# An expert stage of twelve rounds, four of them with three expert units, in a graph and mixture-of-experts kernel

**Profile.** One profiled execution on the slowest core, in us unless ns is written; L12 is line 12 of the kernel. 1 busy time (PEld: TensorE's weight loads), 2 busy tenths in 40 slices (PEclk: granted clock), 3 DMA queues, 4 the chain that ended last, 5 costly groups with the idle time before them and its releaser, 6 DMA issues.

```text
span 321.8 us, 7386 instructions
## 1 busy us (share of the span) xinstructions
PE 310.0 (96%) x2009; PEld 171.8 (53%) x2010; DVE 218.6 (68%) x823; ACT 200.5 (62%) x547; POOL 68.2 (21%) x67
## 2 busy tenths in 40 slices
PE   7999999999999999989999999999999999999992
PEld 3556666665665765677777773433333333333330
DVE  4999999999989995165646777366855444444441
ACT  3988797797797797744345445595455555555520
POOL 1120000000000000860000012007586444333312
PEclk9999999999999999999999999999999999999997
DMA  7950089600000000096042058805455223111200
GB/s 223 342 171 0 2 288 390 235 0 0 0 0 0 0 1 2 2 343 245 35 151 81 33 165 237 318 3 163 134 168 149 89 85 99 55 65 51 65 21 7
DMA packets 16922, 35.54 MB, mean 110 GB/s; under 512 B 1798, under 2 KB 2602, under 8 KB 16894
## 3 DMA queue, kind: packets, MB, share of 16 engines
q1 hardware_dynamic: 11694, 21.77, 19.4%
q0 software_dynamic: 3616, 10.61, 11.0%
q10 hardware_dynamic: 1584, 2.84, 2.4%
HBM read 30.01 MB, written 6.30 MB: 113 GB/s over the span
## 4 chain that ended last, share of the span: by engine, by line
PE 79%; DVE 6%; issue 2%; DMA 1%; POOL 0%; ACT 0%; POOLq 0%; DVEq 0%; ACTq 0%
PE bankB L1607 14%; PE bankA L1488 14%; PE bankA L1607 14%; PE bankA L1425 9%; PE bankB L1450 8%; PE bankC L1469 8%; DVE ring L915 3%; PE bankC L1645 3%; PE bankT L1598 2%; PE bankT L1515 1%; PE bankR L1408 1%; PE bankR L1523 1%; DMA mid<-node_rows,node_i 1%; PE bankA L1719 1%; DVE ring L913 1%
## 5 line engine op out<-in xcount | busy, mean ns | idle before, releaser
L915 DVE TENSOR_SCALAR ring<-tabs,lists 128x280 bf16<-128x280 f16 x330 | 79.2, 284 | 1.1
L602 ACT ACTIVATE ring<-tabs,lane_half 128x128 bf16<-128x128 f16 x208 | 65.8, 395 | 0.1
L1488 PE MATMUL bankA<-beta,lhs 128*128 128x512 f32 x200 | 54.0, 409 | 0.0
L1425 PE MATMUL bankA<-ring 128*128 128x280 bf16 (+27 forms) x603 | 46.3, 228 | 0.4 <-DVE ring L915 0.3
L1609 PE MATMUL bankA<-w2x,part 128*64 128x512 f32 x96 | 43.4, 593 | 0.0
L1607 PE MATMUL bankA<-w2x,part 128*64 x96 | 43.4, 593 | 0.0
L1425 PEld LDWEIGHTS bankA<-ring 128*128 128x128 bf16 x603 | 40.2, 97 | 3.6 <-DVE ring L915 0.9
L1488 PEld LDWEIGHTS bankA<-beta,lhs 128*128 128x128 f32 x200 | 35.4, 189 | 6.6 <-issue 0.2
L753 ACT COPY w2x<-w_sb 128x2048 f32 x13 | 24.8, 1907 | 21.0 <-PE bankB L1609 16.0
L1450 PE MATMUL bankB<-w_graph,xT 128*128 128x512 f32 x80 | 37.0, 605 | 0.0
L744 ACT ACTIVATE part<-bankC,b1T 128x64 f32<-128x64 f32 x96 | 21.2, 328 | 25.3 <-PE bankC L1645 24.4
(11 more groups left out here) (234 smaller groups left out, 480.7 us busy)
## 6 DMA issues: line engine op xcount, KB each, us to landing
w_sb<-in_L_ffn_W SPq DMA_DIRECT2D x8, 1024.0 KB, 9.8
w2x<-in_L_ffn_W SPq DMA_DIRECT2D x8, 1024.0 KB, 11.9
node_rows<-w2x ACTq DMA_DIRECT2D x10, 257.0 KB, 3.3
w2x<-in_x SPq DMA_DIRECT2D x9, 256.0 KB, 7.9
w_graph<-in_L_gnn_wn SPq DMA_DIRECT2D x4, 256.0 KB, 4.8
w_graph<-in_L_gnn_wc SPq DMA_DIRECT2D x1, 1024.0 KB, 7.7
tabs<-tables POOLq DMA_DIRECT2D x1, 380.0 KB, 6.7
bias_b<-in_L_gnn_bias POOLq DMA_DIRECT2D x1, 256.0 KB, 5.0
```

What stands on the lines that cost most here:

```text
L602: last = nc.scalar.activation(ring[:, r, 0:P], iota16[:, 0:P], ACT.Sign, scale=-1.0, bias=lane_half[:, bass.ds(i * TPC + r, 1)])
L915: last = V.tensor_scalar(ring[:, r, P:OH], iota16[:, :], key[:, bass.ds(i * TPC + r, 1)], 1.0 if r in on_act else 2.0, ALU.is_equal, ALU.mult)
L1425: last = mm(bankA[q][:, col:col + n], ring[:, r, 0:P], ring[:, r, P + k0:P + k0 + n], start=start, stop=True, skip_group_check=True)
L1488: last = mm(bankA[par][:, :], lhs[:, par, d, :], beta[:, a, d, :], start=(d, a) == first, stop=True, skip_group_check=True)
```

**Old kernel.**

| what | value |
| --- | --- |
| time, median of 3 runs | 324.43 us (324.08 to 324.81) |
| the profiled execution's own time | 323.75 us |
| its span in the profile | 321.8 us |
| granted TensorE clock, mean | 0.994 |
| TensorE busy | 310.0 us (96%) |
| VectorE busy | 218.6 us (68%) |
| ScalarE busy | 200.5 us (62%) |
| GpSimd busy | 68.2 us (21%) |

**Reference program.**

```python
# x: (1250, 512) f32; 41,250 edges src -> dst
h = layernorm(x)
x = x + h @ wc + segment_mean((h @ wn)[dst], src) + bias
t = layernorm(x)
probs = softmax(t @ Wr + br)            # 8 experts
G, idx = probs.max(-1), probs.argmax(-1)
h1 = relu(einsum('nh,ehf->nef', t, W1) + b1)      # W1: (8, 512, 512)
eo = einsum('nef,efh->neh', h1, W2) + b2          # W2: (8, 512, 512)
x = x + G[:, None] * eo[idx]
```

**Change tried.** Lanes are still grouped by expert, but the units of 64 lanes are followed by units of 32. The first eight rounds hold two units of 64 lanes; the last four hold one unit of 64 and two of 32, of three experts. That makes 12 rounds of 28 units. In a mixed round each pair of matmuls becomes a group of three (64, 32 and 32 columns), VectorE copies a third expert's W1 and W2, and ScalarE's relu takes twelve pieces. The routing works out for each token whether it lies in a 64-lane or a 32-lane unit, and `last_slots` and `gate_slots` have more and narrower matmuls. The end of the stage is rearranged: the last round's W2 copies go to other buffers, and its relu no longer waits for the round before.

```diff
-UNITS = (N - NEXP) // U + NEXP
-R = -(-UNITS // 2)
-UN = 2 * R
+QU = U // 2
+REST = (N - K1 * U - NEXP) // QU + NEXP
+ONE = NEXP // 2
+TWO = -(-(REST - NEXP - 2 * ONE) // 4)
+RB = R1 + TWO
+R = RB + ONE
+AU = 2 * TWO + ONE
+B0 = K1 + AU
+UN = B0 + 2 * ONE
...
+                def all_three(bank, tokens, at, own, third, fourth, c0=0, c1=KC):
+                    for c in range(c0, c1):
+                        mm(bank[0:U, :], tokens[:, c * P:c * P + U], own[:, bass.ds(at + c * H, H)],
+                           start=c == 0, stop=c == KC - 1, skip_group_check=True)
+                        for p0, copied in ((U, third), (U + QU, fourth)):
+                            last = mm(bank[p0:p0 + QU, :], tokens[:, c * P + p0:c * P + p0 + QU],
+                                      copied[:, c * H:(c + 1) * H], start=c == 0, stop=c == KC - 1, skip_group_check=True)
+                    return last
...
                 def w2_copy(j):
+                    own = [expert_of(u) for u in units_of(j)[1:]]
                     wait_for(dve, s("y_done"), j)
+                    V.tensor_copy(w2s, w2_sb[:, bass.ds(own[0] * W, W)]).then_inc(s("w2s_ready"), 1)
+                    if j >= RB:
+                        V.tensor_copy(w2t, w2_sb[:, bass.ds(own[1] * W, W)]).then_inc(s("w2t_ready"), 1)
+                def w1t_copy(j):
+                    e = expert_of(units_of(j)[2])
+                    dve.wait_ge(s("h_done"), j)
+                    dve.wait_ge(s("y_ready"), RB - 2)
+                    V.tensor_copy(w1t, w1_sb[:, bass.ds(e * W, W)]).then_inc(s("w1t_ready"), 1)
+                def last_w2():
+                    own = [expert_of(u) for u in units_of(R - 1)[1:]]
+                    dve.wait_ge(s("h_done"), R)
+                    V.tensor_copy(w1s, w2_sb[:, bass.ds(own[0] * W, W)]).then_inc(s("w2s_ready"), 1)
+                    V.tensor_copy(w1t, w2_sb[:, bass.ds(own[1] * W, W)]).then_inc(s("w2t_ready"), 1)
...
+                lefts = ch.mark(V.scalar_tensor_tensor(left[:, :], taken[:, :], -2.0, tiles_i[:, :], ALU.mult, ALU.add))
+                tile_32(FIRST, NT)
+                paired = ch.mark(V.tensor_scalar(pairs_i[:, :], left[:, :], 0.5, 0.5, ALU.subtract, ALU.mult))
...
+                ft = [P, NT, 3, NEXP]
+                ch.link(V.tensor_tensor(held_late[:, :, :, :], hot[:, :, :].unsqueeze(2).broadcast_to(ft),
+                                        places[:, :, :].unsqueeze(1).broadcast_to(ft), ALU.mult))
+                dve.wait_ge(s("lanes_ready"), 3)
+                lanes_32(FIRST, NT).then_inc(s("lanes_ready"), 1)
+                ch.link(V.tensor_reduce(placed[:, :, :], held_late[:, :, :, :], AX, ALU.add))
+                ch.need(unpushed)
+                V.tensor_tensor(in_b[:, :], rank_tile[:, :], placed[:, :, 1], ALU.is_ge)
+                V.tensor_tensor(in_a[:, :], rank_tile[:, :], placed[:, :, 1], ALU.is_lt)
+                V.tensor_tensor(at_a[:, :], unit_f[:, :], placed[:, :, 0], ALU.add)
+                found = ch.mark(V.tensor_tensor(at_b[:, :], rank_32[:, :], placed[:, :, 2], ALU.add))
+                ch.need(found)
+                V.scalar_tensor_tensor(at_a[:, :], in_b[:, :], float(2 * UN), at_a[:, :], ALU.mult, ALU.add)
+                ch.link(V.scalar_tensor_tensor(at_b[:, :], in_a[:, :], float(2 * UN), at_b[:, :], ALU.mult, ALU.add))
+                ch.link(V.tensor_tensor(slot_tile[:, :], at_a[:, :], at_b[:, :], ALU.min))
...
                 for j in range(R1, R):
                     h_evac(j)
+                    if j == R - 1:
+                        last_w2()
+                    if RB <= j + 1 < R:
+                        w1t_copy(j + 1)
                     if j + 2 < R:
                         xs_norm(j + 2)
                     add_b2(j - 1)
-                    if j == R - 1:
-                        last_w2()
                     result(j - 1)
...
             def gate_slots():
                 pe.wait_ge(s("sent_ready"), 3)
-                to_slots(lambda i, h: sent[:, i, :, h * R:(h + 1) * R], NT, bankR, 0, (NPAY - 1) * R,
-                         start=True).then_inc(s("at_slots"), 1)
+                groups = ((low, R1, 0, R, True), (high, 0, 0, R1, True), (high, two, R1, TWO, False),
+                          (third, two + TWO, RB, ONE, False), (fourth, two + TWO + ONE, RB, ONE, False))
...
+                for j in range(RB, R - 1):
+                    up(j, j % 2)
+                    down(j - 1, (j - 1) % 2)
+                    h_turn(j)
+                    if j + 2 < R:
+                        xs_turn(j + 2)
+                up(R - 1, (R - 1) % 2)
+                down(R - 2, (R - 2) % 2, lambda: h_turn(R - 1))
+                down(R - 1, (R - 1) % 2)
```

More of the change, by code:

```diff
@@ L45 @@
 K1 = 2 * R1
+REST = (N - K1 * U - NEXP) // QU + NEXP
[6 more added lines that the diff above has]
+UN = B0 + 2 * ONE
+SLOTS = R * P
 GATE_SCALE = 8192.0
@@ L53 @@
 BASE = [P * r // TPC - MARGIN for r in range(TPC)]
+COLUMN_UNITS = (list(range(1, K1, 2)) + list(range(0, K1, 2)) + list(range(K1, 2 * RB, 2)) + list(range(2 * RB, B0))
+                + list(range(K1 + 1, 2 * RB, 2)) + list(range(B0, UN, 2)) + list(range(B0 + 1, UN, 2)))
 def segments(r):
@@ L199, in build @@
         gather_at = mid[:, g0 + ETP:g0 + 2 * ETP].bitcast(i32)
-        second_w1 = mid[:, (R1 + 5) * ROW:(R1 + 5) * ROW + W]
+        second_w1 = mid[:, (R - R1 + 1) * ROW - W:(R - R1 + 1) * ROW]
+        w1t = mid[:, 0:W]
         xT = sb("xT", [P, KC * P], f32)
@@ L212, in build @@
         lane_hot = chunk[:, :, 0:U]
+        lane_32 = chunk[:, :, U:U + QU]
         tabs = sb("tabs", [P, T_COLS], f32)
@@ L282, in build @@
         tiles_i = sb("tiles_i", [P, NEXP], i32)
-        before = sb("before", [P, 2, NEXP, NEXP], f32)
-        tiles_to = sb("tiles_to", [P, NEXP], f32)
-        first_slot = sb("first_slot", [P, NEXP], f32)
+        before = sb("before", [P, 3, NEXP, NEXP], f32)
+        taken_b = sb("taken_b", [P, NEXP], f32)
+        rank_32 = sb("rank_32", [P, NT], i32)
         past = carve(UN * NEXP).rearrange("p (j e) -> p j e", j=UN)
@@ L298, in build @@
         slot_tile = sb("slot_tile", [P, NT], f32)
[L299 to L302, removed]
+        tile_hot = carve(NT * UN).rearrange("p (i u) -> p i u", i=NT)
+        sent_node = lane_half[:, 0:NT * UN // 2].bitcast(f16).rearrange("p (i u) -> p i u", i=NT)
+        w2t = mid[:, spent[0]:spent[0] + W]
+        second_xT = carve_late(H)
+        sent = carve_late(NT * (NPAY - 1) * UN // 2).bitcast(f16).rearrange("p (i v u) -> p i v u", i=NT, v=NPAY - 1)
+        hT1, hT2 = carve_late(H), carve_late(H)
+        held_late = carve_late(NT * 3 * NEXP).rearrange("p (i a e) -> p i a e", i=NT, a=3)
         full_i = sb("full_i", [P, NEXP], i32)
         firsts = sb("firsts", [P, 2, NEXP], f32)
-        held = carve(FIRST * 2 * NEXP).rearrange("p (i a e) -> p i a e", i=FIRST, a=2)
+        held_flat = carve(FIRST * 2 * NEXP)
+        held = held_flat.rearrange("p (i a e) -> p i a e", i=FIRST, a=2)
+        starts = held_flat[:, 0:3 * NEXP].rearrange("p (a e) -> p a e", a=3)
+        places = held_flat[:, 3 * NEXP:6 * NEXP].rearrange("p (a e) -> p a e", a=3)
+        b_from, b_upto = held_flat[:, 6 * NEXP:7 * NEXP], held_flat[:, 7 * NEXP:8 * NEXP]
+        pairs_i = held_flat[:, 8 * NEXP:9 * NEXP].bitcast(i32)
+        left = held_flat[:, 9 * NEXP + 3 * NT:10 * NEXP + 3 * NT]
+        placed = held_flat[:, 9 * NEXP:9 * NEXP + 3 * NT].rearrange("p (i a) -> p i a", i=NT)
+        eq_flat = eqmax.rearrange("p i e -> p (i e)")
+        at_a, at_b, in_a, in_b = (eq_flat[:, k * NT:(k + 1) * NT] for k in range(4))
         span = sb("span", [P, FIRST, 2], f32)
@@ L314, in build @@
         node_i, out_i = sb("node_i", [P, R], i32), sb("out_i", [P, R], i32)
[L315 removed]
+        gate_s = carve_late(R)
         bankA = [pb(f"bankA{q}", [P, H]) for q in range(QB)]
@@ L366, in row_of, with units_of @@
             return first_row if j == 0 else carved_row if j == 1 else spare_row[:, :] if j == 2 else rows[:, j - R1, :]
+        def units_of(j):
+            return (2 * j, 2 * j + 1) if j < RB else (j + RB, B0 + 2 * (j - RB), B0 + 2 * (j - RB) + 1)
         def copied_w1(j):
@@ L378, in hT_of @@
             if isinstance(j, int) and 1 <= j < R1:
-                at = (R1 + 2 + j) * ROW
-                return mid[:, at:at + H]
-            return hidT
+                return (hT1, hT2)[j - 1]
+            return bias_b[:, :] if isinstance(j, int) and j == R - 1 else hidT
         def y_bank(j, par):
@@ L542, in rest @@
                     gather_rows(j)
-                pool.wait_ge(s("exp_rows"), 4)
+                pool.wait_ge(s("exp_rows"), 7)
                 for j in range(2):
@@ L740, in relu @@
                     act.wait_ge(s("h_turned"), j + 1)
+                    lanes = ((0, U), (U, P)) if j < RB else ((0, U), (U, U + QU), (U + QU, P))
                     for c in range(c0, c1):
[L742 to L745, removed]
```

(151 more changed lines are left out.)

47 lines of the change are left out of this document (6 added, 41 removed).

**Predicted.** TensorE was taken to bound the expert stage. From 324.4 us, two rounds fewer took off 16.1 us and routing, gate matmuls and waits added 4.0 us, giving 312.3 us, range 310 to 316.

**Effect.** New time over old: 1.0759, so slower.

The changed kernel takes 349.08 us (347.62 to 349.91, 4 runs); beside it the kernel before took 324.25 us (323.85 to 324.81). The ratio is 1.0759, 95% interval 1.0719 to 1.0799: slower by 24.8 us. The profiled execution's span is 347.4 us against 321.8, at a granted clock of 0.991 against 0.994.

What follows compares the result with a forecast made beforehand.

Steps and rivals of the forecast that it cites:

- What bounds the kernel: Expert stage: TensorE is busy for all of a steady 8.04 us round, so two rounds fewer save 16.1 us.
- The price of a mixed round: Mixed rounds: one 64-lane and two 32-lane matmuls cost as much as a 64-lane pair, so a round takes 8.04 us.
- The strongest way to the other side: Mixed rounds: three groups not side by side, nearly twice 8.04 us each, some 28 us more, near 340 us; slower 0.06.
- the 4 us allowed: Added cost: 1 us payload wait, 1.5 us later slip, 0.5 us gate matmuls, 1 us first mixed round and tail.
- VectorE and ScalarE keep up: Mixed rounds: VectorE rises from 3.79 to 6.3 us, ScalarE gets four more activations; both fit under 8.04 us.
- The loss in the routing: Routing ahead of the rounds: TensorE waits about 1 us, the later chain slips 1.5 us, gate matmuls add 0.5 us.
- 1 us for the rest: First mixed round and the tail: 1 us allowed for waits.
- The terms of VectorE's longer chain: Routing: about fifteen more small operations add some 3 us; TensorE waits about 1 us, later chain slips another 1.5 us.

**Why the prediction was wrong.**

**What bounds the kernel: right.** TensorE was taken to set the length of a round of 8.04 us, and two rounds fewer to be worth 16.1 us. With all matmuls of the mixed rounds made 32 wide and the routing ones ordered by width, the stretch from the fourth round's transposes to the end fell from 90.6 to 74.4 us, by 16.2 us.

**The price of a mixed round: wrong, and this is the main cause.** The prediction took one 64-lane and two 32-lane matmuls to cost as much as a pair of 64-lane ones, because the router's 32-wide matmuls run side by side. Its comparison was not of like with like: eight records over 128 columns each took 0.43 us, a round's matmul over 512 columns 0.59 us. The overlap was there all the same, since by columns eight such steps in turn would take about 0.86 us (an estimate from the 0.43 us step of 512 columns) and the next pair started 0.36 us after them. But those matmuls are all of one width, as the pairs of the rounds are. In the mixed rounds the widths differ, and TensorE ran the 64-wide matmul alone and then the two 32-wide ones, 1.98 us for a chunk in place of 0.86 us, a round of 16.95 us in place of 8.04 us. Four rounds lose 4 x 8.9 = 35.6 us (35.0 us by the stretch from the fourth round's transposes to the end, 109.4 us against 74.4 us with equal widths), more than twice the 16.1 us that two rounds fewer give. That the width is the cause, and not the third operand, was shown from both sides: with the matmuls of the last 32 lanes left out, two groups of unequal width still took 1.98 us a chunk and the kernel 348.4 us; with four groups of equal width the round took 8.03 us and the kernel 314.4 us.

The Trainium skill, page "TensorEngine Tiling (Array Packing)", section "Key Properties", says that different tiles can load weights and multiply in parallel, and that a change of the tiling mode, unlike one of the tile, drains TensorE. The traces agree: equal widths start within 0.02 us of each other, while a 64-wide and a 32-wide matmul ran in turn, and each change between them took 0.13 to 0.14 us on top of the steps.

**The strongest way to the other side: it is what happened.** It was named as groups that do not run side by side, nearly twice 8.04 us a round and 340 us in all, with a chance of 0.06. It put the round at 15 us, and the 1.9 us that it was short of 16.95 us are the changes of width, 15 of 0.13 us a round, which it had not; with them its 340 us come to about 348 us, and the routing beyond the 4 us allowed makes up the rest. The chance was too low: no row of the profile before had matmuls of two widths meant to run side by side, and where the width changed the trace before already showed a price. At the end of a steady round of that kernel, where the 128-wide transposes follow the 64-wide matmuls with no wait shown:

```profile
246.78 0.59 PE L1609 MATMUL bankA<-w2x,part 128*64 128x512 f32 x1
247.30 0.66 PE L1645 MATMUL bankC<-tabs,hid 128*128 128x128 f32 x4
```

The transposes start 0.52 us after the last matmul, where the pairs step by 0.43 us: 0.09 us more at the change of width.

**VectorE and ScalarE keep up: right.** VectorE was reckoned at 6.3 us of a mixed round; with four groups of equal width it was busy 6.14 us in a round of 8.03 us, and ScalarE 4.73 us.

**The loss in the routing: the direction right, the size low, and part of it for another reason.** The prediction had 1 us of waiting for the payload, 1.5 us of later slip and 0.5 us of gate matmuls, 3 us, and 1 us for the rest. The loss up to the fourth round's transposes was 6.4 us. By TensorE's start times, counted from the ranks, it is 0.4 us until the slot matmuls start, 2.05 us for the slot matmuls, 0.7 us from there to the transposes of rows, 2.0 us for the gate matmuls, and 1.3 us in the first half of the fourth round.

The terms of VectorE's longer chain were too high: 0.4 us where 1 us was reckoned before the slot matmuls, 0.7 us where 1.5 us was reckoned behind them. The step that failed is that the added narrow matmuls were priced by their number, 0.5 us for the gate ones and no term for the slot ones. Forty slot matmuls took 2.44 us and fifty gate matmuls 2.98 us while the widths changed within each block; ordered by width the same ones took 0.82 and 1.15 us. With that order the loss up to the fourth round's transposes was 2.25 us in place of 6.4 us, about 1.1 us of it the chain and 1.2 us the larger number of matmuls, not far from the 3 us reckoned.

**The clock was not in the sum.** From 229.0 to 232.5 us, behind the gate matmuls, the granted clock was 0.63, a mix of 2.4 and 1.2 GHz, and pairs of matmuls stepped by up to 0.9 us in place of 0.43 us. The first half of the fourth round, 3.6 us before, took 4.9 us. Ahead of it TensorE had waited 1.07 us and then run narrow matmuls with a change of width in each block. The wait alone doesn't account for it: with those matmuls ordered by width TensorE waited 1.08 us at the same place, and the clock stayed at 1.00. That order changes the length of the narrow matmuls along with the changes of width, and each kernel has one trace, so which of the two brought the clock down stays open.

**The sum, corrected:** 324.2 - 16.1 (two rounds) + 35.6 (four mixed rounds) + 6.4 (routing and clock) = 350.1 us, measured 349.1 us. The remaining 1.0 us is less than the 2.3 us between the fastest and the slowest run of the changed kernel; 0.6 us of it are the mixed rounds, 35.0 us by the stretch in place of 35.6 us.

**What to carry to other kernels.**

Before columns of TensorE are divided unequally, check that every matmul meant to run side by side has the same width: a unit of 64 beside units of 32 is better given as two of 32, which here took 34.7 us off. Where widths must change, do all matmuls of one width first. Overlap read from a trace holds for the shapes in that row; when a change mixes shapes that no row has side by side, that is the first thing to measure, and the case that they don't overlap deserves a chance larger than a few per cent.

The timed kernels with four equal groups gave lanes 32 to 63 the weights of expert 0 from a fixed address, which is another expert's than theirs, so they show the price of the shape and are not a finished form. One that copies the right expert's W1 and W2 for those lanes adds two copies a round, of 1.23 us on VectorE or 1.9 us on ScalarE. In a round of 8.03 us these have 1.9 and 3.3 us free, so by this estimate both copies on one of them don't fit and one on each does; it was not tried.

**What the runs showed of the hardware.**

- Four 32-wide fp32 matmuls over 512 columns, with different moving operands and one bank, took 0.43 to 0.46 us a step, as long as a pair of 64-wide ones (0.43 us).
- A 64-wide and a 32-wide matmul ran in turn (1.98 us a chunk), though they write to different partitions; a change of width took 0.13 to 0.14 us beyond the steps. Busy time does not show this: TensorE was busy 16.95 of 16.95 us in the slow round and 8.03 of 8.03 us in the fast one.
- A change of width weighs most on small matmuls: forty slot matmuls in ten blocks took 2.44 us with 19 changes and 0.82 us with one, so a change cost 0.09 us where one of these matmuls and its partner take about 0.04 us (an estimate, 0.82 us by twenty pairs).
- All four kernels with the slot and gate matmuls in the mixed order show, in their one trace each, a stretch of half clock that begins while such matmuls run and lasts until 222 us in one, 232 us in another and 234 us in two; the kernel before and the one with its slot and gate matmuls ordered by width show none there. It may not come in every execution: one of the four timed runs of the changed kernel had a mean granted clock of 0.995 and took 347.6 us, where the traced one had 0.991 and 349.2 us.
